# Two graph-attention layers on eight cores: attention vectors spread over the partitions by products with a column of the identity, and score columns summed on VectorE

## The diff under test

Turned weights are no longer loaded. All vectors and biases come as 22 rows of 128 values on 22 partitions of one 128x128 tile. A product with a column of the identity as stationary operand, broadcast to 128 columns, spreads one such row over all partitions; four of them fill a bank (`spread_vectors`, for A, b1, two halves of B, and C). VectorE multiplies the weights by the spread vectors with an accumulator, one instruction for each k tile, head and side: 4 for A (reading PSUM), 16 for B and 8 for C (reading copies that ScalarE makes). GpSimd adds W2's four k tiles (`sum_weights`), so that the column sums take one product with W2 in place of four, and two short ones for b2 in place of one on a single row. The warm-up falls from 10 products to 4 and starts on the first constant. On all engines the order of the steps and the banks are changed; B1's spread stands between A's first projections and A's first `spread`.

```diff
-        vec = sb("vec", [P, 16])
-        row = sb("row", [1, HD + D])
+        PIECE = {"A": 0, "B0": 4, "B1": 8, "C": 12, "b1": 16, "b2": 20}
+        vec = sb("vec", [P, P])
...
-            load_turned_weights(A)
             load_weights(A)
...
+            def sum_weights():
+                pool.wait_ge(C.s_wld, DMA)
+                pool.wait_ge(s_wab, C.cols)
+                pool.tensor_tensor(WS[:, 0:2, :], C.W[:, 0:2, 0, :], C.W[:, 2:4, 0, :], ALU.add).then_inc(s_wsum2, 1)
+                pool.wait_ge(s_wsum2, 1)
+                pool.tensor_tensor(WS[:, 2, :], WS[:, 0, :], WS[:, 1, :], ALU.add).then_inc(s_wsum2, 1)
...
+            def copy_vectors(n, b):
+                act.wait_ge(s_att[n], 1)
+                to = C.att[:, :, :] if n == "C" else B.att[:, int(n[1]), :]
+                v = PS[b][:, :].rearrange("p (j f) -> p j f", j=2) if n == "C" else PS[b][:, :]
+                nc.scalar.activation(to, v, ACT.Copy).then_inc(s_attc[n], 1)
...
-            def score_columns(L, b):
-                dve.wait_ge(s_wsum, L.nth)
-                nc.vector.tensor_copy(L.W[:, :, :, 0:2],
-                                      PS[b][:, 0:L.KT * L.H * 2].rearrange("p (k h j) -> p k h j", k=L.KT, h=L.H))\
-                    .then_inc(s_wab, 1)
-
+            def score_columns(L, k, heads, done, b=0):
+
+                dve.wait_ge(L.s_wld, (B.KT if L is B else 1) * DMA)
+                for n in {"A": ("A",), "B": ("B0", "B1"), "C": ("C",)}[L.name]:
+                    dve.wait_ge(s_att[n] if L is A else s_attc[n], 1)
+                for h in heads:
+                    for j in range(2):
+                        if L is A:
+                            v = PS[b][:, j * D:(j + 1) * D]
+                        else:
+                            v = L.att[:, j, h * L.F:(h + 1) * L.F]
+                        if done > 2:
+                            dve.wait_ge(s_wab, done - 2)
+                        nc.vector.scalar_tensor_tensor(out=L.prod[:, j, :], in0=L.W[:, k, h, 2:L.F + 2], scalar=1.0, in1=v,
+                                                       op0=ALU.mult, op1=ALU.mult, accum_out=L.W[:, k, h, j:j + 1])\
+                            .then_inc(s_wab, 1)
+                        done += 1
...
+            def pick(i):
+
+                return ident[:, i:i + 1].to_broadcast([P, P])
+
+            def spread_vectors(n, b):
...
+                pe.wait_ge(s_cst, CONSTANTS + 1)
+                pe.wait_ge(s_small, DMA)
+                for q in range(BANK // P):
+                    last = nc.tensor.matmul(PS[b][:, q * P:(q + 1) * P], pick(PIECE[n] + q), vec[:, :], start=True, stop=True)
+                last.then_inc(s_b1r if n == "b1" else s_att[n], 1)
 
             def column_sums(b):
                 take_bank(b, [s_b2x], 1)
-                pe.wait_ge(s_small, 2 * DMA)
-                pe.wait_ge(C.s_wld, DMA)
-                pe.wait_ge(s_wab, C.nth)
-                for k in range(C.KT):
-                    if k == 1:
-                        nc.tensor.matmul(PS[b][:, 2:D + 2], ones[0:1, :], row[:, HD:HD + D], start=False, stop=False)
-                    last = nc.tensor.matmul(PS[b][:, 0:D + 2], minus[:, :], C.W[:, k, 0, :], start=(k == 0),
-                                            stop=(k == C.KT - 1))
+                pe.wait_ge(s_small, DMA)
+                pe.wait_ge(s_wsum2, 2)
+                nc.tensor.matmul(PS[b][:, 0:D + 2], minus[:, :], WS[:, 2, :], start=True, stop=False)
+                for q in range(D // P):
+                    last = nc.tensor.matmul(PS[b][:, 2 + q * P:2 + (q + 1) * P], pick(PIECE["b2"] + q), vec[:, :],
+                                            start=False, stop=(q == D // P - 1))
                 last.then_inc(s_cs, 1)
...
-            pe.wait_ge(s_cst, CONSTANTS)
+            pe.wait_ge(s_cst, 1)
             t0, t1, t2, t3 = graphs
-            warm_up(2, 10)
-            score_sums(A, 0)
-            bias_rows(6)
-            project_a(1, 1, t0)
-            project_a(0, 7, t0)
-            spread(A, 0, 4, t0)
-            project_a(0, 3, t1)
+            warm_up(3, 4)
+            spread_vectors("A", 4)
+            spread_vectors("b1", 6)
+            spread_vectors("B0", 5)
+            project_a(0, 4, t0)
+            project_a(1, 2, t0)
+            spread_vectors("B1", 6)
+            spread(A, 0, 7, t0)
+            project_a(0, 5, t1)
             project_a(1, 0, t1)
```

More of the change, by code:

```diff
@@ L41, in __init__, with gat_kernel @@
         self.before = at - SLOTS + 1
-def gat_kernel(nc, x, xT, adj, adjT, w0, w0T, w1, w1T, w2, w2T, vectors, rows, out):
+def gat_kernel(nc, x, xT, adj, adjT, w0, w1, w2, vectors, out):
     NB, N, D = x.shape
@@ L311, in _ @@
             normalise_first(t1)
-            scale(3, t0)
[L313 to L324, removed]
+            diagonal(t1)
+            scale(0, t0)
+            scale(1, t0)
+            rstd_first(t2)
+            normalise_first(t2)
+            scale(2, t0)
+            diagonal(t2)
+            scale(3, t0)
             rstd_first(t3)
             normalise_first(t3)
+            scale(3, t1)
             scale(2, t1)
-            scale(3, t1)
+            scale(1, t1)
+            scale(0, t1)
+            sum_weights()
+            low_c(0, t0)
+            split_weights(C)
+            low_c(1, t0)
+            low_c(1, t1)
+            scale(1, t2)
+            low_c(0, t1)
+            scale(0, t2)
+            diagonal(t3)
             scale(3, t2)
-            diagonal(t3)
-            low_c(0, t1)
             scale(2, t2)
[L333 to L339, removed]
             scale(2, t3)
             scale(3, t3)
+            scale(1, t3)
+            scale(0, t3)
+            rstd(t0)
             low_c(1, t2)
             low_c(0, t2)
+            normalise(t0)
             rstd(t1)
@@ L457, in _ @@
             load_table()
[L458 to L462, removed]
+            copy_vectors("B0", 5)
+            values(A, 0, 0, 4, t0)
+            values(A, 1, 0, 2, t0)
+            leaky_both(A, 7, t0)
+            copy_vectors("B1", 6)
             exp_row(A, 1, t0)
             values(A, 1, 0, 0, t1)
[L465 to L469, removed]
+            values(A, 0, 0, 5, t1)
+            exp_row(A, 0, t0)
+            copy_row(A, 1, 0, t0)
+            leaky_both(A, 1, t1)
+            copy_row(A, 0, 3, t0)
             elu_exp_first(1, 0, t0)
@@ new lines, in _ @@
+            exp(2, t0)
+            elu_exp_first(1, 2, t3)
+            relu_first(0, 1, t3)
+            relu_first(1, 2, t3)
+            weights_copy(1, 5, t0)
+            exp(3, t0)
+            weights_copy(0, 6, t0)
+            high_b(7, t2)
+            leaky(3, 4, t1)
+            leaky(2, 2, t1)
+            weights_copy(2, 6, t0)
+            leaky(0, 1, t1)
+            leaky(1, 5, t1)
+            exp(3, t1)
+            weights_copy(3, 6, t0)
+            exp(2, t1)
+            high_b(1, t3)
@@ new lines, in _ @@
+            exp(1, t1)
+            weights_copy(3, 6, t1)
+            elu_exp(0, 3, t0)
+            exp(0, t1)
+            leaky(1, 7, t2)
+            weights_copy(2, 2, t1)
+            high_c(0, t0)
+            weights_copy(1, 3, t1)
+            elu_exp(1, 4, t0)
+            round_weights(C)
+            elu_exp(1, 1, t1)
+            weights_copy(0, 2, t1)
+            leaky(3, 0, t2)
+            exp(1, t2)
+            high_c(1, t0)
+            elu_exp(0, 4, t1)
+            leaky(0, 7, t2)
@@ L542, in _ @@
+            leaky(2, 0, t2)
+            high_c(1, t1)
+            exp(3, t2)
+            high_c(0, t1)
+            exp(2, t2)
+            exp(0, t2)
+            leaky(2, 4, t3)
+            weights_copy(1, 6, t2)
+            leaky_both(C, 2, t0)
+            leaky(1, 3, t3)
+            weights_copy(0, 6, t2)
             exp_row(C, 0, t0)
-            leaky(1, 0, t2)
+            leaky(3, 0, t3)
             exp_row(C, 1, t0)
-            high_c(0, t1)
-            copy_row(C, 0, 6, t0)
@@ L565, in _ @@
[L565 to L568, removed]
+            exp(2, t3)
+            copy_row(C, 0, 4, t0)
+            weights_copy(3, 5, t2)
+            leaky(0, 6, t3)
+            exp(3, t3)
+            copy_row(C, 1, 1, t0)
+            exp(1, t3)
+            weights_copy(2, 3, t2)
+            exp(0, t3)
+            weights_copy(2, 5, t3)
+            elu_exp(1, 4, t2)
+            weights_copy(1, 0, t3)
@@ new lines, in _ @@
+            residual_sum(0, 1, t1)
+            low_b(6, t0)
+            inverse_sum(A, 0, 0, t2)
+            stats(A, t1)
+            inverse_sum(A, 1, 7, t2)
+            least_row(A, 0, 4, t3)
+            meanvar(A, t1)
+            least_row(A, 1, 4, t3)
+            variance(t1)
+            values_b(1, 0, 3, t0)
+            values_b(0, 0, 5, t0)
+            residual_exp(0, 0, t2)
+            residual_exp(1, 7, t2)
+            residual_sum(1, 7, t2)
+            residual_sum(0, 0, t2)
@@ L832, in _ @@
-            least(2, 0, t1)
```

(201 more changed lines are left out.)

472 lines of the change are left out of this document (140 added, 332 removed).

## The computation

```python
# stage A
Wh = h @ W                                  # W: 256 x 256
e = leaky_relu((Wh @ a1)[:, :, None] + (Wh @ a2)[:, None, :], 0.2)
x = layernorm(x + elu(softmax(where(adj == 0, -1e9, e), axis=2) @ Wh))
# stages B and C: the same form, gat_layer(x, mask, W, a_src, a_dst, bias)
xl = (x @ W).reshape(B, N, H, F)
asrc = einsum('bnhf,hf->bnh', xl, a_src);  adst = einsum('bnhf,hf->bnh', xl, a_dst)
e = where(mask, leaky_relu(asrc + adst, 0.2), -1e9)
out = einsum('bsdh,bshf->bdhf', softmax(e, axis=1), xl) + bias
h = elu(gat_layer(x, ..., W1, ..., b1));  h = gat_layer(h, ..., W2, ..., b2)
x = layernorm(x + h)
```

## The kernel as it stood

| | |
|---|---|
| median of 3 runs | 103.84 us (103.74 to 104.06) |
| the profiled execution | 103.95 us |
| span of the profiled core (core 0) | 102.2 us |
| spans of the eight cores | 98.4 to 102.2 us |
| TensorE (PE) busy | 94.0 us, 92% of the span |
| ScalarE (ACT) busy | 76.4 us, 75% |
| VectorE (DVE) busy | 63.7 us, 62% |
| GpSimd (POOL) busy | 44.1 us, 43% |
| DMA, all queues | 8.01 MB |
| TensorE share of the chain that ended last | 88% |
| a VectorE sum over 128x256 with PSUM (residual, mean of 8) | 420 ns |
| VectorE's read of an accumulator (mean of 32) | 83 ns |

### One profiled run, no edit

How to read it: one execution, slowest core, us unless ns; L and a number is a source line. 1 busy time by engine, 2 the same in 40 slices (tenths; PEclk the granted TensorE clock), 3 DMA queues, 4 the chain that set the end, 5 groups by cost and what they waited for, 6 DMA issues and landing times.

```text
span 102.2 us, 2015 instructions; the slowest of 8 cores (98.4 to 102.2 us)
## 1 busy us (share of the span) xinstructions
PE 94.0 (92%) x584; PEld 82.3 (81%) x584; DVE 63.7 (62%) x250; ACT 76.4 (75%) x208; POOL 44.1 (43%) x88
## 2 busy tenths in 40 slices
PE   4999979999999999999999999999999999999700
PEld 4993755997898899988899988999988899985500
DVE  0002104685879699974987997589442359967771
ACT  2200149869989999999999999999999997377100
POOL 4000000005900607899468690599946350080480
PEclk9999999999999999999999999999999999999995
DMA  0879999999600000000000000000300000003023
GB/s 0 254 180 271 282 325 290 260 300 292 218 6 6 0 0 0 6 0 0 0 0 3 6 3 0 0 0 0 106 6 0 0 0 0 0 0 105 8 100 106
DMA packets 8541, 8.01 MB, mean 78 GB/s; under 512 B 593, under 2 KB 8273, under 8 KB 8530
## 3 DMA queue, kind: packets, MB, share of 16 engines
q1 hardware_dynamic: 8384, 7.87, 25.5%
q10 hardware_dynamic: 146, 0.01, 0.1%
HBM read 6.83 MB, written 1.05 MB: 77 GB/s over the span
## 4 chain that ended last, share of the span: by engine, by line
PE 88%; POOL 3%; issue 2%; DVE 2%; ACT 1%; POOLq 1%
PE PS L1046 14%; PE PS L1036 12%; PE PS L983 11%; PE PS L996 11%; PE PS L969 8%; PE PS L1018 7%; PE PS L1008 6%; PE PS L935 5%; PE PS L960 5%; PE PS L1025 4%; PE PS L943 2%; PE PS L953 2%; PE PS L1055 2%; POOL y L284 1%; DVE statC L728 1%
## 5 line engine op out<-in xcount | busy, mean ns | idle before, releaser
L291 POOL TENSOR_SCALAR probB<-probB,rdenB 128x256 f32<-128x256 f32 x32 | 14.9, 484 | 9.3 <-DVE rdenB L651 9.2
L399 ACT ACTIVATE probB<-probB,aminB 128x256 f32<-128x256 f32 x32 | 16.6, 558 | 0.0
L1046 PE MATMUL PS<-probTB,VB 128*128 128x256 f32 x64 | 16.4, 381 | 0.0
L264 POOL TENSOR_TENSOR rstdA<-veA,power 128x2 f32<-128x2 f32 x4 | 2.8, 710 | 27.0 <-DVE nmA L668 27.0
L624 DVE CUSTOM_DVE_ANT_0 probB<-PS,gate_bc 128x256 f32<-128x256 f32 x32 | 12.0, 420 | 3.6 <-ACT PS L380 3.0
L380 ACT ACTIVATE PS<-PS,VB 128x256 f32<-128x256 f32 x32 | 13.1, 481 | 0.2 <-PE PS L1008 0.2
L1046 PEld LDWEIGHTS PS<-probTB,VB 128*128 128x128 f32 x64 | 11.0, 190 | 1.0
L373 ACT ACTIVATE VA<-PS 128x258 f32<-128x258 f32 x8 | 3.0, 389 | 11.0 <-PE PS L969 10.9
L299 POOL TENSOR_TENSOR inlC<-hidT,inhC 128x512 fp32r<-128x512 f32 x6 | 7.7, 1288 | 6.4 <-ACT inhC L453 6.4
L996 PE MATMUL PS<-WhC,inhC 128*128 128x258 f32 x32 | 10.2, 318 | 0.0
L412 ACT ACTIVATE probTB<-PS 128x512 f32<-128x512 f32 x16 | 10.1, 653 | 0.0
(11 more groups left out here) (105 smaller groups left out, 239.7 us busy)
## 6 DMA issues: line engine op xcount, KB each, us to landing
xTin<-x_t SPq DMA_DIRECT2D x4, 256.0 KB, 6.7
adj_in<-adj SPq DMA_DIRECT2D x4, 256.0 KB, 6.9
xres<-x SPq DMA_DIRECT2D x4, 256.0 KB, 7.5
adjT_in<-adj_t SPq DMA_DIRECT2D x4, 256.0 KB, 8.0
out<-y SPq DMA_DIRECT2D x3, 256.0 KB, 2.7
WTB<-L_gnn_W_t SPq DMA_DIRECT2D x1, 512.0 KB, 8.9
WB<-L_gnn_W SPq DMA_DIRECT2D x2, 256.0 KB, 8.7
WTC<-L_gnn_W_t SPq DMA_DIRECT2D x1, 512.0 KB, 8.8
```

What stands on the lines that cost most here:

```text
L291: last = pool.tensor_scalar(p, p, B.rden[t.at][:, k, h:h + 1], 1.0, ALU.mult, ALU.mult)
L399: last = nc.scalar.activation(p, p, ACT.Exp, bias=B.amin[t.at][:, k, h:h + 1], scale=-1.0, accum_out=den[t.at][:, k, h:h + 1])
L1046: last = nc.tensor.matmul(PS[b][:, o:o + N], B.V[t.slot][:, k, h, 2:B.F + 2], B.probT[h][t.slot][:, k, :], start=(k == 0), stop=(k == NT - 1))
```

## On the chip

Faster: a run takes 1.0% less time than it did.

The changed kernel takes 102.72 us (median of 4 runs, 102.63 to 103.24) against 103.91 us before (median of 4). The ratio is 0.9898, with a 95% interval of 0.9853 to 0.9944: 1.2 us faster, where 2.8 us was forecast.

What follows compares the result with a forecast made beforehand. TensorE was taken to bound the kernel, ScalarE a close second. 3.8 us saved in the dense stretch plus 0.2 at the start, less 0.7 and 0.5 charged, gave 2.8 us less: 101.0 us, range 99.0 to 103.3 us.

Steps and rivals of the forecast that it cites:

- the dense stretch: TensorE hardly pausing until 93.5 us: B's and C's score products and most column sums leave, C's spread comes, net 3.8 us removed.
- its charges: Time added on other engines: 0.7 us for ScalarE's copy of C's vectors and 0.5 us for VectorE's score sums.
- The eight recorded instructions of the column sums: Column sums on TensorE: eight wide products become one, removing about 1.9 of 2.2 busy us.
- b2's four short instructions: Column sums on TensorE: four short b2 products replace one row pair, charged at about 0.5 us.
- the second limit: ScalarE, busy for 29.81 us between 50 and 80 us, was called a close second limit behind TensorE.
- 0.7 us for a copy: ScalarE's full stretch: it gains a copy of C's vectors, charged at 0.7 us.
- 0.5 us for VectorE's sums: VectorE gains about 9 us of score sums, partly ahead of work TensorE waits for, charged at 0.5 us.
- The strongest way to be slower: B's sixteen VectorE sums before graph 0's normalisation make TensorE wait 5 us: 105 us; chance 0.08 for slower by over 0.3%.
- the prediction gave 0.2 us: At the start: A's projections come 0.7 us earlier, B1's spread takes most of that back, leaving 0.2 us gained.
- the slow pace: TensorE at about half rate at the start: 24 spread passes at 4.64/20 us each, 5.6 us.
- 0.7 us earlier was forecast: At the start, A's projections were expected 0.7 us earlier, from a shorter warm-up and dropped A sums and bias row, against spreads.

## Review

### Why the direction was right and the size wrong

**The main cause: the gain is in the first 15 us, in how early TensorE reaches its full rate, and only the cores that ended last have it.** Before the change, three of eight cores ran A's first projection at half rate (3.81 us for eight passes) and reached the first transpose of graph t0's weights at 16.5 us; three others ran it at the full rate (2.0 us), were there at 12.8 to 13.0 us, and ended at 98.4 to 98.6 us where the first three took 102.1 to 102.2 us. The metric is that of the slowest core. After the change all cores are at the full rate by then (1.9 to 2.2 us) and reach the first transpose at 13.8 to 15.1 us. The last core gains about 1.5 us there, the earliest ones lose 1 us. What shows it is the kernel before with nothing but six more warm-up products: 102.24 us, 1.7 us faster for more work, and 0.5 us faster than the changed kernel.

The Trainium skill ("TensorE: Matmul & The Clock Gate", What's actually happening) says that "the default state is throttled, and activity releases the throttle", with 1.2 GHz and 2.4 GHz as its levels. The rows agree: equal instructions differ by a factor of about two (3.81 and 2.01 us), and on a core on which TensorE had already run at the full rate, the same eight passes took 3.47 us at a granted clock of 0.55. On the latest cores the clock is listed as 1.00 all along, and the factor alone tells it. Why the rise came late on some cores the rows do not show: ahead of A's projection the late and the early cores ran the same instructions, a warm-up, eight passes of 2 columns and a bias product on a single row. With six more warm-up products, or with 24 passes of 128 columns in place of the narrow ones, no core was late.

**The prediction said that 3.8 us of TensorE's work leave the dense stretch and counted all of it. This is the step that failed.** With its charges it expected 2.6 us behind the start; measured there were 0.2 us more, and 1.3 us less once the stall told below was gone. Taking 4.2 us of such work out of the kernel before, with the long warm-up and nothing added elsewhere, brought 0.4 us (102.24 to 101.82 us). The removed products all lay in the first 38.8 us behind the first transpose, where TensorE's list goes through stage A and the start of B. There a full TensorE (20.00 of 20 us between 30 and 50 us) was not a limit: without the products it waited 2.0 us for B's low part from VectorE and 1.3 us for A's weights from ScalarE. In the following 46.9 us nothing was removed from TensorE in that kernel, and they stayed 46.8 to 46.9 us in every variant, also with less work for ScalarE. Whether TensorE's work would count in full there (30.00 of 30 us busy from 50 to 80 us) was not tried.

Two small slips in this term nearly cancel. The eight recorded instructions of the column sums are four products, and two instructions (0.6 us) remain of them, so 1.6 and not 1.9 of the 2.2 us left; b2's four short instructions took 0.6 us, but the bias row that they replaced had taken 0.7 us (`PE MATMUL PS<-row,ones 1*128 1x256`), so nothing had to be charged for them.

**The prediction took ScalarE for the second limit and charged 0.7 us for a copy, and 0.5 us for VectorE's sums.** Leaving eight passes (about 3.0 us) out of ScalarE gave 0.2 us. Leaving all 24 of VectorE's sums for B and C out of the changed kernel, with the stall gone, gave nothing: 84.1 us behind the first transpose against 84.3 us. The charge for the sums was too high, and that for the copy probably was; the copy alone was not tried.

**The strongest way to be slower was said to be VectorE's sums in front of graph t0's normalisation, with TensorE waiting for 5 us.** TensorE did wait there, 2.01 us, but for another reason, to which the prediction gave no price: GpSimd's split of W1 (2.4 us) and VectorE's gate of graph t3 began together, and the gate took 2.62 us instead of 0.41. With the split held back until the normalisation was done, and the gate made later, the stretch fell from 85.8 to 84.3 us and the time from 102.72 to 101.79 us. Moving the gate alone did not help (103.17 us): the normalisation then took 2.80 us instead of 0.72. In the kernel before, the split waited for ScalarE's rounding of W1, so the normalisation (24.38 us) began ahead of it (24.89 us), and VectorE's work beside it read PSUM; the new order brought the two together.

**At the start the prediction gave 0.2 us, by the slow pace.** The slow pace of the spreads was right on the slowest core: 24 passes took 5.28 us, 5.6 us was forecast. It was wrong to price what follows at the slow pace too: there A's projection ended 1.6 us earlier than before. And it began 0.4 us later where 0.7 us earlier was forecast, since TensorE, its short warm-up done, stood 1.6 us until the load of the vectors landed, a wait that the prediction left out.

**The sum as measured:** about -1.5 us at the start, +1.5 us from the collision, and -1.3 us behind the start from less TensorE work and the new order together (85.6 us before, 84.3 us without the collision). That makes -1.3 us, against a measured -1.2 us. How the last term divides between the removed work and the order was not tried. So the direction was right by luck: behind the start, from which the forecast took nearly all its gain, there was none, and what made the kernel faster was priced at 0.2 us.

### What to carry to other kernels

When the metric is that of the slowest core, compare the starts of several cores before pricing anything: equal instructions at half the rate on some of them can be worth more than the change itself; here the start gave 1.5 us where 0.2 us had been priced. A busy share of 100% does not make work on that engine worth its duration: leaving out 4.2 us here gave 0.4 us. Leave the work out once and see whether the time follows. After reordering, look for single instructions several times as long as their likes, and for what the other of VectorE and GpSimd does at that moment.

### What the runs showed of the hardware

- TensorE's rise to the full rate came at about 6 us on one core and 13.9 us on another, in one execution of the kernel before. The clock column said 1.00 between 9.6 and 13.4 us on core 0, where eight passes of 258 columns took 3.8 us instead of 2.0; the rate has to be read from equal instructions. The clock can also fall back: on core 6 the score sums (0.95 us) and the bias product (1.12 us) ran at the full rate, TensorE then waited 0.41 us for a load, and A's projection took 3.47 us at a granted clock of 0.55.
- Some VectorE instructions stand while a GpSimd instruction runs. A 128x512 gate from SBUF to SBUF took 2.62 us instead of 0.41, and two 128x256 normalisations 2.80 us instead of 0.72, each when a GpSimd subtraction had begun about 0.06 us earlier; the subtraction kept its 2.4 us. The Trainium skill ("SBUF — State Buffer", SBUF: two separate sides) says that the two share a port pair as an exclusive lock, held for a whole instruction, for a VectorE instruction in a 2-port mode or with two SBUF inputs. The trace agrees in that the stalled gate ended within 0.3 us of the split's end. Which of the two conditions the normalisation, with one tensor from SBUF, meets is not shown. Before the change, VectorE's passes with one input from PSUM and one from SBUF took their usual 0.42 us beside the same split.
- In the changed kernel the load of the vectors' tile, issued at 0.79 us on core 2, released the first spread at 4.73 us there and at 3.70 us on core 6. The first transpose still differs by 1.3 us between cores.
